# The second attention's tile table and packing, moved from the end of one round into slots 9 and 11 of the next

### What does this kernel compute?

```python
x = x + attn_a(layernorm(x));  x = x + ffn(layernorm(x))     # x: 16 sequences x 512 x 256
x = x + attn_b(layernorm(x));  x = x + ffn(layernorm(x))

# attn_b, chunks of 128, D = 512
q, k, v = h @ Wq + bq, h @ Wk + bk, h @ Wv + bv;  gate = sigmoid(h @ Wg + bg)
local = softmax(causal(q_c @ k_c.T / sqrt(D))) @ v_c
cross = q_c @ state;  state = state + k_c.T @ v_c
out = ((local + cross) * gate) @ Wo + bo

# ffn, T tokens, 16 experts in 4 groups, 4 picks
scores = sigmoid(flat @ Wg.T)
topk_idx, topk_w = route(scores, bias)      # best 2 groups, best 4 experts of them
y_e = relu2(flat @ W1[e].T) @ W2[e].T;  out = sum over picks of topk_w * y_e + shared
```

### What does the change do?

The packing of a group leaves slot 18 of the round of its last routing (s = 4, 8, 12). The table now runs in slot 9 and the packing in slot 11 of the next round (s = 5, 9, 13). For the last group both run in slot 19 of the last round, where they were in slot 18. In the same slots 9 and 11 VectorE also adds the bias to a projection of v; in slot 10 it does a layer norm's variance and the choice of expert groups, in slot 12 the layer norm's scaling. After those come the choice of experts (`choose`, slot 13) and TensorE's counting of the picks (`rX`, slot 16), which waits for it.

```diff
-    MOMENT_SLOT, RLOG_SLOT, SCALE_SLOT, GROUP_SLOT, CHOOSE_SLOT, PLACE_SLOT, TABLE_SLOT = 15, 1, 2, 10, 13, 17, 18
+    MOMENT_SLOT, RLOG_SLOT, SCALE_SLOT, GROUP_SLOT, CHOOSE_SLOT, PLACE_SLOT, TABLE_SLOT, PACK_SLOT = 15, 1, 2, 10, 13, 17, 9, 11
...
                         if s >= 1 and e == PLACE_SLOT:
                             place(s - 1)
                             weigh(s - 1)
-                        if s >= 1 and e == TABLE_SLOT and s % BATCH == 0:
+                        if s > BATCH and e == TABLE_SLOT and s % BATCH == 1:
                             table(s // BATCH - 1)
+                        if s > BATCH and e == PACK_SLOT and s % BATCH == 1:
                             pack(s // BATCH - 1)
+                        if s == nseq and e == NSLOT - 1:
+                            table(NG - 1)
+                            pack(NG - 1)
```

### What does the profiler show before the change?

The page is one execution under the profiler, slowest core; times in us unless marked ns, Lnnn a source line. Parts: engine busy times, 40 slices in busy tenths (PEclk is TensorE's granted clock), DMA queues, the critical chain, the costliest instruction groups (busy, mean ns, idle before and its releaser), DMA issues. The chain is left out here.

```text
span 3355.6 us, 59289 instructions
## 1 busy us (share of the span) xinstructions
PE 2860.8 (85%) x17712; PEld 2178.6 (65%) x17728; DVE 2210.2 (66%) x5557; ACT 1476.3 (44%) x3002; POOL 1405.8 (42%) x1606
## 2 busy tenths in 40 slices
PE   6999899899996669888979999889889838899982
PEld 4556556556564448777867777667667627788871
DVE  8778777877874767764546667567567444466653
ACT  3454444454453225555754343332333306566640
POOL 1333332332332355555124433546544514555555
PEclk9999999999997779999989999999999969999996
DMA  2111121121113337677762222333332237788874
GB/s 67 65 65 52 56 75 52 46 84 47 53 68 108 102 135 240 232 242 257 256 203 78 70 73 70 110 98 95 110 98 73 102 117 272 259 300 308 304 252 127
DMA packets 206294, 454.65 MB, mean 135 GB/s; under 512 B 28304, under 2 KB 119568, under 8 KB 204944
## 3 DMA queue, kind: packets, MB, share of 16 engines
q1 hardware_dynamic: 156816, 316.37, 27.6%
q0 software_dynamic: 49152, 134.28, 12.3%
HBM read 215.15 MB, written 234.88 MB: 134 GB/s over the span
## 5 line engine op out<-in xcount | busy, mean ns | idle before, releaser
L370 POOL TENSOR_SCALAR_AFFINE_SELECT a_pt<-a_pt 128x512 f32<-128x512 f32 (+1 forms) x320 | 178.0, 556 | 668.9 <-ACT a_pt L470 668.3
L470 ACT ACTIVATE a_pt<-a_S 128x384 f32<-128x384 f32 (+3 forms) x640 | 254.6, 452 | 266.1 <-PE a_S L768 262.8
L1035 POOL DMA_INDIRECT slots<-f_xn,k_picks x256 | 256.8, 1003 | 268.1 <-DVE k_picks L1378 112.4
L1789 POOL DMA_INDIRECT k_yg<-made,k_picks x224 | 226.0, 1009 | 337.8 <-DVE k_xin L1949 198.2
L2550 POOL DMA_INDIRECT f_yg<-made,k_picks x256 | 250.5, 978 | 195.9 <-PE f_Z L2747 74.9
L618 DVE TENSOR_REDUCE a_mx<-a_FB 128x2 f32<-128x384 f32 (+4 forms) x512 | 275.8, 590 | 27.2 <-PE a_FB L743 16.1
L740 PE MATMUL a_FB<-a_kb,a_qb 128*128 128x192 bf16 (+4 forms) x1008 | 200.9, 264 | 59.8 <-DVE a_mx L618 52.1
L1803 POOL DMA_INDIRECT slots<-b_staged,k_picks x160 | 159.5, 997 | 110.3 <-issue 42.0
L781 PE MATMUL a_PV<-a_pt,a_vv 128*32 128x192 f32 (+4 forms) x2048 | 197.7, 370 | 2.7 <-POOL a_pt L377 2.6
L768 PE MATMUL a_S<-a_qs,a_ks 97*128 97x384 f32 (+3 forms) x640 | 178.2, 361 | 15.6 <-issue 15.3
L740 PEld LDWEIGHTS a_FB<-a_kb,a_qb 128*128 128x128 bf16 x1024 | 102.0, 100 | 136.9 <-DVE a_mx L618 89.6
(11 more groups left out here) (415 smaller groups left out, 7585.0 us busy)
## 6 DMA issues: line engine op xcount, KB each, us to landing
f_xg<-slots SPq DMA_DIRECT2D x160, 512.0 KB
made<-f_ye SPq DMA_DIRECT2D x160, 512.0 KB
slots<-a_zeros SPq DMA_DIRECT2D x16, 2560.0 KB, 9.2
a_xin<-in_x SPq DMA_DIRECT2D x16, 512.0 KB, 10.1
x_after_a<-a_xres SPq DMA_DIRECT2D x16, 512.0 KB, 2.9
f_xin<-x_after_a SPq DMA_DIRECT2D x16, 512.0 KB
f_wexp<-in_w_exp SPq DMA_DIRECT2D x8, 1024.0 KB, 12.5
bases<-f_xin SPq DMA_DIRECT2D x16, 512.0 KB, 4.6
```

The lines of the kernel that those rows point to most:

```text
L370: ins = nc.gpsimd.affine_select(out=v[:, :, 0:P], in_=v[:, :, 0:P], compare_op=ALU.is_ge, fill=0.0, base=0, pattern=[[0, nh], [1, P]], cha ...
L470: nc.scalar.activation(pt[:, u % 4, b * w:(b + 1) * w], S[:, s_bank[2 * u + b], 0:w], ACT.Exp).then_inc(e_done, 1)
L1035: nc.gpsimd.indirect_dma_start(out=slots[s // BATCH][:, :], out_offset=bass.IndirectOffsetOnAxis(ap=picks[:, i:i + 1], axis=0), in_=xn[:, ...
L1789: nc.gpsimd.indirect_dma_start(out=yg[:, b, k, :], out_offset=None, in_=made[s // BATCH][:, :], in_offset=bass.IndirectOffsetOnAxis(ap=rou ...
```

### What were the times without the change?

| | before |
|---|---|
| time, median of 3 | 3361.63 us |
| the profiled execution: time, span | 3357.45 us, 3355.6 us |
| TensorE busy (PE) | 2860.8 us, 85% |
| VectorE busy (DVE) | 2210.2 us, 66% |
| ScalarE busy (ACT) | 1476.3 us, 44% |
| GpSimd busy (POOL) | 1405.8 us, 42% |
| TensorE's mean granted clock | 0.932 |
| packing runs in attention b | 4, the last at 2741.8 us |

### What was predicted before the run?

Where the change acts, TensorE was taken to set the pace, standing still twice a round for VectorE. The terms, -17 - 6 + 20 + 3 = 0 us, were leaned to -3 us: 3358 us, range 3345 to 3373 us.

### What happened to the run time?

Run time went up by 0.6%.

The changed kernel takes 3386.78 us (median of 10 runs, 3373.57 to 3393.09) against 3365.01 us of the kernel before (10 runs): ratio 1.006, 95% interval 1.0043 to 1.0076. It is 21.8 us slower, and outside the forecast range.

A forecast was written before the change was run, and what follows sets the result against it.

The forecast's parts named there:

- TensorE's 5.8 us of idle before the softmax's transposes, with 2 us of clock, three times over: Slot 4 of rounds 5, 9 and 13: TensorE's wait behind the packing disappears, saving 17 us, plus 6 us of clock.
- the work in slots 9 and 11 passes through VectorE to the choice of experts, about 6.6 us each, 20 us in all, for which TensorE waits: Counting in slot 16, rounds 5, 9 and 13: TensorE's wait of 4.10 us grows by about 6.6 us, adding 20 us.
- The scatters start some 8 us later, but GpSimd has the first slots of the next round to catch up.: GpSimd's scatters after the moved packing: they start some 8 us later, with no term for it in the sum.
- Clock: 3 us for the longer wait.: At TensorE's wait before the counting, where the clock is low already (0.69): 1 us each, 3 us added.
- The way to lose that was named: Rounds 9 and 13 have less VectorE idle, clock falls for longer: 31 + 6 against 23 saved, about 3376 us.

### Why was the prediction wrong?

The forecast was 3358 us (3345 to 3373), made of 23 us saved and 23 us added. The kernel took 3386.78 us, 21.8 us more than before. The main cause is that GpSimd's scatters, which wait for the packing, start 8 us later in three rounds; that alone is worth about 17 us, and the forecast had nothing for it. Two thirds of the forecast saving weren't there either, while the added work of VectorE cost less than was forecast. Rounds are counted here from one softmax maximum of VectorE to the next.

**Saved: TensorE's 5.8 us of idle before the softmax's transposes, with 2 us of clock, three times over. This step failed.** It was read in one place, where round 4 ends, and multiplied by three. Once it was right: round 4 became 7.8 us shorter (60.3 to 52.5 us). That it is 5.8 + 2 to the tenth is chance, as the rounds are counted from VectorE's softmax, which came earlier by the 10.3 us of packing less 2.4 us of wait; but TensorE's transposes did lose their 5.80 us of idle, and the matmuls between them and the transposes of yT in slot 13 of round 5 then took 30.6 us instead of 32.7, so the 2 us of clock were right too. Rounds 8 and 12 gave nothing (61.5 to 64.4 us and 60.6 to 62.0 us). In the kernel before, VectorE began the softmax right behind the packing of round 8, which looks the same as in round 4; but in rounds 7 and 9, with no packing, it had idled 11.8 us in that place, and the 10.3 us of packing fitted into it. With the packing gone from round 8, VectorE idled 11.82 us there. TensorE's own wait before the transposes was 4.04 and 3.17 us behind these two packings, not 5.80, and losing 1.6 and 3.2 us of it shortened neither round. Some 15 us of the forecast saving did not exist. The trace of the kernel before had it: of the ten times that the softmax began from round 5's end on, VectorE had idled for 5.3 to 11.9 us in eight, and in none of the two behind a packing. What tells a cost from a filling is the same place in a round without the packing.

**Added: the work in slots 9 and 11 passes through VectorE to the choice of experts, about 6.6 us each, 20 us in all, for which TensorE waits.** The size of the delay was right: the choice came 5.9, 6.7 and 9.5 us later, 22.1 us. TensorE's wait before the counting grew by less, 1.5, 1.6 and 5.6 us (4.10, 2.78 and none before, 5.62, 4.41 and 5.60 after); a wait of 3.24, 3.24 and 2.99 us that the forecast hadn't seen stood at TensorE's transposes of yT in slot 13, where ScalarE's copies had come late behind VectorE's variance. And the way from these waits to the time was wrong. With that work done in slots 9 and 11 in addition, and the scatters left where they were, TensorE waited as long and the choice was as late, but the kernel was only 7.1 us slower. From the choice to the next softmax it took 13.0 us there, against 15.2 to 18.5 us in the kernel before, so the late choice used up time that the end of the round had held anyway. That the scatters hold it up is an inference: rounds without scatters take 9.1 us for it.

**"The scatters start some 8 us later, but GpSimd has the first slots of the next round to catch up."** The 8 us were right (8.3, 7.9 and 10.1), and counted as nothing. This is the step that failed most, and the main cause of the measured loss: 0 in the forecast, about 17 us in the runs. With the same VectorE work in both kernels, letting the first scatter wait for the packing in slot 11 took the kernel from 3370.78 to 3388.89 us, and the three rounds from 66.0, 66.1 and 66.1 us to 72.6, 71.8 and 70.6 us. The forecast looked at GpSimd's time, and the loss stands in TensorE's: in round 5, with the scatters held, its transposes at the end of the round came with six gaps, 5.2 us in all, that no semaphore explains, and with the scatters on time there were none. With the whole change these gaps, over the scores, the transposes and the matmuls behind them, are 6.6 us. How the scatters bring them about is open. Issuing the 16 scatters takes 20.8 us from the first start to the last, and the next softmax began 3.65 us after the last start in the changed kernel (2.65 us before). In a kernel in which GpSimd alone was made to wait, for the choice of experts, the softmax of round 6 came before the last scatters, round 5 took 55.1 us and round 6 74.2 us, and the kernel 3373.94 us: the loss went into the next round.

**Clock: 3 us for the longer wait.** Not confirmed. In the 10 us from the counting of round 5 on, the granted clock was 0.85 in the changed kernel and 0.71 before; over the whole round it was 0.91 against 0.88, in round 9 0.84 against 0.89, in round 13 0.91 against 0.94. Over rounds 1 to 14 TensorE's busy time grew by 7.8 us for the same number of matmuls, of 24.3 us in all, so a part of the loss can be clock; no run separates it.

**The way to lose that was named: the whole 10.3 us reach the counting in rounds 9 and 13, 3376 us.** Round 13 came close (9.5 us), but with VectorE's work added and nothing else changed the kernel lost 7 us in all, so it isn't what happened.

With the first group alone moved the kernel took 3363.29 us against 3363.67 (ratio 1.0002, 0.999 to 1.0014): there the 7.8 us saved and the 8.3 us added meet. The loss is that of the second and third groups, which gave up nothing and paid as much (rounds 9 and 13 became 6.6 and 11.9 us longer). The terms do not close: 7 us for VectorE's work and 17 for the late scatters, less 8 for round 4, are 16 us, and some 6 of the 21.8 us have no place; the intervals are as wide.

### What carries over to other kernels?

Before a cost seen in one round of a pipeline is multiplied by its rounds, look at the same place in a round that lacks it: if the engine idles there as long, the work is free where it is. And when a step moves, follow every semaphore that it raises, not only the engine that it runs on. Here a wait of GpSimd, an engine with 42% of its time in use, cost about 17 us, and 10 us of added work on VectorE, on which TensorE waits, cost 7 us.

### What did the hardware show?

TensorE's matmuls come with gaps at the end of a long run of back-to-back indirect DMAs of GpSimd. In the kernel before, rounds 5 to 13, with 16 scatters each, take 58 to 64 us and rounds 1 to 3, without any, 52.5 us, though the extra work is GpSimd's and the queues' alone. TensorE's rows of the changed kernel at the end of round 5, a timeline while scatters were issued every 1.27 us from 2093.5 to 2112.3:

```profile
2101.95 3.40 PE L2338 MATMUL b_DB<-b_kT,b_qT 128*128 128x128 f32 x29
2105.62 0.27 PE L2338 MATMUL b_DB<-b_kT,b_qT 128*128 128x128 f32 x1 [0.27 <-issue]
2107.03 0.48 PE L2338 MATMUL b_DB<-b_kT,b_qT 128*128 128x128 f32 x2 [1.14 <-issue]
2107.34 0.27 PE L2315 MATMUL b_Y<-k_ident,b_xn 128*128 128x128 f32 x1
2109.15 0.38 PE L2315 MATMUL b_Y<-k_ident,b_xn 128*128 128x128 f32 x2 [1.53 <-issue]
2110.57 0.37 PE L2315 MATMUL b_Y<-k_ident,b_xn 128*128 128x128 f32 x1 [1.05 <-issue]
2111.98 0.80 PE L2315 MATMUL b_Y<-k_ident,b_xn 128*128 128x128 f32 x3 [1.03 <-issue]
2113.41 0.37 PE L2315 MATMUL b_Y<-k_ident,b_xn 128*128 128x128 f32 x1 [0.63 <-issue]
2114.81 1.65 PE L2350 MATMUL b_PV<-b_qT,b_kT 128*128 128x384 f32 x2 [1.03 <-issue]
```

Five of the seven gaps stand between matmuls of one group (32 scores, twice four transposes), where the program has no wait. The windows view of the same kernel over this stretch (length, busy us and instructions of TensorE, its weight load, VectorE, ScalarE and GpSimd, granted clock, DMA share, GB/s):

```profile
2105.00:2115.00 10.00, 3.32 (x16) 1.94 (x15) 0.00 (x0) 1.97 (x2) 5.80 (x6) 0.72 0.26 92
```

TensorE is busy for 3.32 of 10 us and VectorE for none, and the DMA engines are busy for 26%, so their load as such does not explain it. The same matmuls with the scatters started 8 us earlier, from the windows view of the kernel that leaves the packing where it was and has VectorE do the same work once more:

```profile
2104.00:2113.00 9.00, 9.00 (x56) 7.83 (x55) 2.49 (x9) 3.33 (x5) 5.92 (x6) 0.90 0.40 141
```

There GpSimd issued scatters too, six in these 9 us, but had paused for 3.31 us after the first ten. In the kernel in which the first scatter waits for the choice of experts, the scores and transposes at the end of round 5 ran unbroken as well, while only the third to the sixth of the scatters were being issued back to back:

```profile
2103.17 3.73 PE L2336 MATMUL b_DB<-b_kT,b_qT 128*128 128x128 f32 x32
2106.74 1.04 PE L2313 MATMUL b_Y<-k_ident,b_xn 128*128 128x128 f32 x8
```

So a scatter beside a matmul is not enough. Loading of instructions does not explain the gaps either: with VectorE's work twice and the scatters held, the trace has no transfer on an instruction queue from 2103 to 2115, and 5.2 us of gaps. Whether it is the length of the unbroken run that matters, and what in the chip holds TensorE up, no run here settles.

A reading of ends goes with it. The last of those score matmuls ends at 2107.5 by its row, and the softmax that waits for it starts at 2115.01. The Trainium skill's page "Perfetto Trace Analysis", section "Summary: the profiler window per engine type", says that a TensorE row runs from the start of its prefetch to an estimated end. The 7.5 us between the two rows are in line with that, but don't show it: a late signal would look the same. When the last score matmul really ended, the trace doesn't say.
